# VectorE makes the whole product of state and r; GpSimd leaves the recurrence

**Trace summary.** How to read it: one execution, slowest core, us unless ns; L and a number is a source line. 1 busy time by engine, 2 the same in 40 slices (tenths; PEclk the granted TensorE clock), 3 DMA queues, 4 the chain that set the end, 5 groups by cost and what they waited for, 6 DMA issues and landing times.

```text
span 1795.0 us, 19587 instructions
## 1 busy us (share of the span) xinstructions
PE 1538.0 (86%) x6272; PEld 1004.9 (56%) x6272; DVE 1167.5 (65%) x2648; ACT 597.3 (33%) x1126; POOL 397.0 (22%) x259
## 2 busy tenths in 40 slices
PE   7766899889998899888999889988998889988485
PEld 5644576546654575545755466555765557554232
DVE  2895369843996449963698538974499636984131
ACT  1101225412444125432244224541255223541162
POOL 3240122222221222212222212222222122221001
PEclk9878999999999999999999999999999999999698
DMA  8332243125331262222532253312722234312500
GB/s 321 90 94 54 52 96 89 53 54 96 82 88 37 42 130 76 71 41 68 105 83 59 54 90 85 91 38 41 135 71 71 41 78 96 93 47 41 77 1 12
DMA packets 69449, 136.46 MB, mean 76 GB/s; under 512 B 7392, under 2 KB 46560, under 8 KB 68064
## 3 DMA queue, kind: packets, MB, share of 16 engines
q1 hardware_dynamic: 69344, 135.08, 32.6%
HBM read 116.20 MB, written 18.86 MB: 75 GB/s over the span
## 4 chain that ended last, share of the span: by engine, by line
PE 38%; DVE 29%; issue 22%; POOL 5%; ACT 5%; DVEq 0%; POOLq 0%; ACTq 0%
PE ps L821 15%; DVE S L665 8%; PE ps L828 7%; DVE xab L712 6%; DVE AB L660 6%; PE ps L967 4%; DVE S L674 3%; PE ps L930 3%; PE ps L872 2%; POOL S L380 2%; PE ps L949 2%; ACT PT L490 1%; PE ps L836 1%; POOL at_t L397 1%; PE ps L899 1%
## 5 line engine op out<-in xcount | busy, mean ns | idle before, releaser
L665 DVE TENSOR_TENSOR_SCAN S<-wT,s,AB 128x256 f32<-128x256 f32 x512 | 345.2, 736 | 17.0 <-DVE AB L660 2.9
L380 POOL TENSOR_TENSOR S<-S,rT 128x512 f32<-128x512 f32 (+1 forms) x128 | 209.2, 1634 | 606.7 <-DVE S L665 567.3
L930 PE MATMUL ps<-S,pick 128*128 128x256 f32 x1024 | 264.6, 404 | 49.9 <-POOL S L380 49.9
L483 ACT ACTIVATE xab<-xab,nmax 128x256 f32<-128x256 f32 x512 | 218.3, 498 | 241.0 <-DVE nmax L712 241.0
L930 PEld LDWEIGHTS ps<-S,pick 128*128 128x128 f32 x1024 | 195.6, 198 | 137.7 <-issue 100.5
L967 PE MATMUL ps<-PT,vaug_t 128*32 128x512 f32 x512 | 243.6, 598 | 3.5 <-ACT sx_t L479 2.3
L712 DVE CUSTOM_DVE_ANT_0 xab<-ps,sx_t 128x256 f32<-128x256 f32 x512 | 185.7, 418 | 62.0 <-PE ps L949 35.8
L626 DVE SCALAR_TENSOR_TENSOR xab<-ps,vec,sx_t 128x256 f32<-128x256 f32 x160 | 68.3, 478 | 173.6 <-PE ps L872 173.6
L660 DVE TENSOR_TENSOR AB<-AB,kT 128x1020 f32<-128x1020 f32 x128 | 172.4, 1347 | 2.5 <-ACT wT L465 2.1
L490 ACT COPY PT<-ps 128x1024 f32<-128x1024 f32 x128 | 128.7, 1005 | 118.9 <-PE ps L967 118.5
L949 PE MATMUL ps<-ident,xab 128*128 128x128 f32 x1024 | 135.5, 275 | 35.7 <-ACT PT L490 34.4
(11 more groups left out here) (135 smaller groups left out, 2010.2 us busy)
## 6 DMA issues: line engine op xcount, KB each, us to landing
AB<-v_scratch SPq DMA_DIRECT2D x128, 512.0 KB
Q<-q_scratch SPq DMA_DIRECT2D x64, 256.0 KB, 10.3
K<-k_scratch SPq DMA_DIRECT2D x64, 128.0 KB, 4.9
x_in_t<-in_x SPq DMA_DIRECT2D x8, 512.0 KB, 3.6
rT<-in_ctxT SPq DMA_DIRECT2D x8, 512.0 KB, 3.4
q_scratch<-kT SPq DMA_DIRECT2D x8, 512.0 KB, 3.0
q_scratch<-rT SPq DMA_DIRECT2D x8, 512.0 KB, 3.2
out_y<-at_t SPq DMA_DIRECT2D x8, 512.0 KB, 2.8
```

The lines of the kernel that those rows point to most:

```text
L380: gp.tensor_tensor(state, state, rT[:, c:c + 1, :].to_broadcast([P, dl, T]), ALU.mult).then_inc(sem["y_low"], 1)
L483: ins = sc.activation(SM[:, (i + 1) % 2, h, :], SM[:, (i + 1) % 2, h, :], ACT.Exp, scale=-1.0, bias=nmax[:, i % 2, h:h + 1])
L665: ins = vv.tensor_tensor_scan(S[:, u % 2, k, :], wT[:, c, :], AB[:, u % NAB, k, :], begin[:, k:k + 1], ALU.mult, ALU.add)
L930: ins = mm(out, pick[:, HS - 1 - dd:HS - 1 - dd + P], S[:, u % 2, k, :], start=False, stop=(dd == HS - 1))
```

**Old kernel.**

| | before |
|---|---|
| median of 3 runs | 1799.7 us (1795.38 to 1800.46) |
| the profiled execution | 1796.69 us, span 1795.0 us |
| TensorE busy | 1538.0 us (86%) |
| VectorE busy | 1167.5 us (65%) |
| ScalarE busy | 597.3 us (33%) |
| GpSimd busy | 397.0 us (22%) |
| granted TensorE clock, mean | 0.963 |

**Reference program.**

```python
u = faaaa[None, :, :, None]

def step(s, rkvw):
    r_t, k_t, v_t, w_t = rkvw
    a = k_t[:, :, :, None] * v_t[:, :, None, :]
    out = jnp.einsum('bhk,bhkd->bhd', r_t, u * a + s)
    return (a + w_t[:, :, :, None] * s, out)
xs = tuple((jnp.moveaxis(t, 1, 0) for t in (r, k, v, w)))
_, outs = jax.lax.scan(step, s0, xs)
```

```python
scores = jnp.einsum('bkgld,bksd->bkgls', q, k) * scale
scores = scores + encoder_attention_mask[:, :, None, :, :]
attn = jax.nn.softmax(scores, axis=-1)
out = jnp.einsum('bkgls,bksd->bkgld', attn, v)
```

**Modification.** VectorE multiplies all four columns of a unit by r in one instruction. The split of the scans into two signalled parts goes, so that one signal per unit comes after the fourth scan, and VectorE waits for that signal before it multiplies (before, it waited for the signal of the scans of its own share, which ran first). GpSimd's instruction, its semaphore `y_low` and the waits for it on TensorE and SyncE go. GpSimd's other work stays.

```diff
-DL = {True: 1, False: 2}
...
-    ruk=1, bonus_ps=1, bonus=1, scan=2 * UNITS, y=UNITS, y_low=UNITS, red=UNITS, att=C,
+    ruk=1, bonus_ps=1, bonus=1, scan=UNITS, y=UNITS, red=UNITS, att=C,
...
-                    if past(b, "scan", 2 * (u - NAB + 1)):
-                        sp.wait_ge(sem["scan"], count(b, "scan", 2 * (u - NAB + 1)))
+                    if past(b, "scan", u - NAB + 1):
+                        sp.wait_ge(sem["scan"], count(b, "scan", u - NAB + 1))
...
                     sp.wait_ge(sem["y"], count(b, "y", UNITS))
-                    alone()
-                    sp.wait_ge(sem["y_low"], count(b, "y_low", UNITS))
                     alone()
...
-                    dl = DL[a is None]
-
-                    pool.wait_ge(sem["proj"], count(b, "proj", RS + 1))
-                    for u in range(UNITS):
-                        pool.wait_ge(sem["scan"], count(b, "scan", 2 * u + 2))
-                        state, c = S[:, u % 2, 0:dl, :], u // NQ
-                        gp.tensor_tensor(state, state, rT[:, c:c + 1, :].to_broadcast([P, dl, T]),
-                                         ALU.mult).then_inc(sem["y_low"], 1)
...
-            def recurrence(b, u, dl):
+            def recurrence(b, u):
...
-                for part in (range(dl, DH), range(dl)):
-                    for k in part:
-                        ins = vv.tensor_tensor_scan(S[:, u % 2, k, :], wT[:, c, :], AB[:, u % NAB, k, :],
-                                                    begin[:, k:k + 1], ALU.mult, ALU.add)
-                    ins.then_inc(sem["scan"], 1)
-
-            def times_r(b, u, dl):
+                for k in range(DH):
+                    ins = vv.tensor_tensor_scan(S[:, u % 2, k, :], wT[:, c, :], AB[:, u % NAB, k, :],
+                                                begin[:, k:k + 1], ALU.mult, ALU.add)
+                ins.then_inc(sem["scan"], 1)
+
+            def times_r(b, u):
 
                 c = u // NQ
-                dve.wait_ge(sem["scan"], count(b, "scan", 2 * u + 1))
-                state = S[:, u % 2, dl:DH, :]
-                vv.tensor_tensor(state, state, rT[:, c:c + 1, :].to_broadcast([P, DH - dl, T]),
+                dve.wait_ge(sem["scan"], count(b, "scan", u + 1))
+                state = S[:, u % 2, :, :]
+                vv.tensor_tensor(state, state, rT[:, c:c + 1, :].to_broadcast([P, DH, T]),
                                  ALU.mult).then_inc(sem["y"], 1)
...
                 pe.wait_ge(sem["y"], count(b, "y", u + 1))
-                pe.wait_ge(sem["y_low"], count(b, "y_low", u + 1))
```

More of the change, by code:

```diff
@@ L636, in before @@
                 dve.wait_ge(sem["proj"], count(b, "proj", WS + 1))
-                recurrence(b, 0, DL[a is None])
+                recurrence(b, 0)
                 dve.wait_ge(sem["proj"], count(b, "proj", RS + 1))
@@ L647, in gates @@
                 vv.tensor_tensor(tok_fm, fm["D"], vT[:], ALU.mult).then_inc(sem["bonus"], 1)
-                recurrence(b, 1, DL[a is None])
+                recurrence(b, 1)
                 dve.wait_ge(sem["proj"], count(b, "proj", GS + 1))
@@ L741, in body @@
                         if 2 <= i < UNITS:
-                            recurrence(b, i, DL[a is None])
+                            recurrence(b, i)
                         if i < UNITS:
-                            times_r(b, i, DL[a is None])
+                            times_r(b, i)
                         if i == 0:
```

**Outcome.** New time over old: 1.0318, so slower.

| | before | after |
|---|---|---|
| median | 1797.54 us (4 runs, 1793.09 to 1800.46) | 1854.2 us (4 runs, 1851.68 to 1857.02) |
| span of the profiled execution | 1795.0 us | 1853.2 us |
| VectorE busy | 1167.5 us | 1230.6 us |
| GpSimd busy | 397.0 us | 187.7 us |
| granted TensorE clock, mean | 0.963 | 0.957 |

The changed kernel is slower: ratio 1.0318, 95% interval 1.0289 to 1.0347. The page of after has these lines (chain by engine, then groups: busy us, mean ns | idle before); they answer to the earlier trace rows.

A forecast was written before the change was run, and what follows sets the result against it. The prediction took VectorE to bound the steps with attention: 70 - 4 + 10 - 8, about 68 us more, with a little for lost pipelining, gives 1870 us, 8 times in 10 within 1842 to 1890; slower 0.96.

The forecast's parts named there:

- VectorE sets the pace in the steps: In the twenty steps VectorE runs without a hole; L660's 6% of the chain makes some 94 of its 128 units.
- counter-argument: GpSimd's product stretches scans and product with k (50 us), TensorE has slack, only 20 us paid: 1770 us; faster given 0.02.
- the term of 10 us for such units: In the 34 or so units where TensorE holds the chain, the longer VectorE step overtakes part of that: plus 10 us.
- 0.75 us more per unit: In VectorE-led units, 0.55 us for the longer product with r plus 0.2 for awaiting its last scan; times 94, 70 us.
- The first sequence pays about 0.47 us a unit: In the first sequence GpSimd had only one column, so each unit pays less than 0.75 us: minus 4 us.
- 8 us less where TensorE waits for GpSimd: At some 20 places, such as an iteration's last unit, TensorE starts about 0.4 us sooner: minus 8 us.

**Why the prediction came out right, and where its terms were off.**

**The main cause.** The kernel went from 1797.5 to 1854.2 us because VectorE's product with r got longer. In the steps that run a unit of recurrence beside a unit of attention, VectorE is the engine that a step waits for, and the change gives it 512 more elements per partition to multiply in each. The product grew from 0.67 to 1.23 us. The step grew from 5.89 to 6.48 us in the six iterations of the loop and from 5.80 to 6.48 in the second, and the recurrences of the seven iterations with attention by 64.2 us. With only one more column moved to VectorE and everything else left, the step was 6.16 us and the recurrences grew by 29.4. With GpSimd's product taken away and VectorE's left short (the kernel then took 1792.6 us), the step stayed at 5.89 us: the cost is in the longer product and not in GpSimd's absence.

**"VectorE sets the pace in the steps."** Right, and more so than the prediction said. It took from a chain share of 6% that VectorE leads in 94 of 128 units and TensorE in 34. The steps show VectorE behind the first unit of every iteration with attention: in one recurrence of the loop VectorE was busy for 100.97 of 104.72 us before and for 110.03 of 113.68 after, and its usual steps agree within 0.02 us. Only at the first unit did it wait for TensorE, 0.46 us before and 1.46 after (the lines stand below, at the counter-argument), and the step behind it still grew from 8.07 to 8.60 us. So no unit paid visibly less because TensorE led it, and the term of 10 us for such units has nothing behind it; a share rounded to whole per cents is a poor counter of units.

**"0.75 us more per unit."** Too high: a loop step grew by 0.59 us. The product's part, 0.55 us, was right (0.56). The wait for its own last scan was put at 0.2 us and measured 0.12: the product now begins 0.03 us after the scans' end, where it had begun 0.09 ahead of it. The prediction had taken the gap between the product with k and the scans, 0.12 us, as the price of any such wait. But that gap held a register instruction too. The second iteration, in which counts are constants and no register is needed, had a gap of 0.03 us before the change already, and its step grew by 0.68, which is 0.56 and 0.12.

**The term that was missing.** The change gave back 0.09 us in each loop step: the gap between the product with k and the scans fell from 0.12 to 0.03 us, as VectorE no longer computes a register there for a wait against a loop counter (15 such register instructions per iteration before, 1 after). Counted by one per unit, the scans' semaphore seems to share its register values with waits for other semaphores of 16 per sequence; that they are shared is inferred. With only the counting by two put back, the gap was 0.12 us again, the step 6.57, and the kernel took 1873.5 us instead of 1854.2. These medians were taken on different occasions; their ratios to the kernel before are 1.0416 and 1.0318. By the profiles 10.3 us of the difference lie in the recurrences and 6.5 behind them, where the clock was lower more often.

**"The first sequence pays about 0.47 us a unit."** Wrong in outcome: its recurrence went from 91.6 to 91.8 us. The change does add 0.29 us of product and 0.12 of wait there, and with GpSimd's product merely taken out the step was 4.69 us and the changed kernel's is 5.10. But before, the two engines held each other up for some 0.42 us a step: GpSimd's product of 256 elements fell on VectorE's product with k, which then took 1.74 instead of 1.21 us, or on the scans, 3.02 instead of 2.68. That contention went with GpSimd's instruction and paid for the longer product. The prediction looked for contention in a usual step with attention, found none that VectorE paid for, and was right for those. With GpSimd loaded with unrelated work in the changed kernel, the first iteration's steps grew by 0.53 us and those with attention by nothing. This is what the Trainium skill says in "SBUF — State Buffer", section "Who interferes with whom": a VectorE instruction with two SBUF inputs contends with a GpSimd instruction that reads SBUF, and one with at most one SBUF input does not, outside the 2-port performance modes. The trace agrees in the product with k (two SBUF tiles, 1.74 against 1.21 us) and in the attention's instruction, which reads PSUM and one SBUF tile and took 0.42 us either way.

**"8 us less where TensorE waits for GpSimd."** About right for one place, too high in their number. At the last unit of a loop iteration the time from the scans' end to TensorE's first sum fell from 1.86 to 1.32 us, 0.54 and not 0.4. But that paid only at the last units: over all eight, with 0.26 in the first and 0.83 in the second, it is 4.3 us, where the prediction counted some 20 places. In the steps before them VectorE's length decides, and there GpSimd's leaving alone gave nothing (5.89 us either way). The 6.4 us saved behind the recurrences is another measure: it counts from the end of VectorE's product, which itself comes 0.56 us later. At an equal clock of 0.98 such a stretch took 102.16 us instead of 103.50.

**The sum.** Predicted +68 us on the measured median before, that is 70 - 4 + 10 - 8; the spans show 64.2 in the iterations with attention, 0.2 in the first, 0.2 ahead of it and 6.4 less behind the recurrences: +58.2, and +56.7 by the medians. That the forecast came this near is luck in part: too few units (94 for 112) at too high a price (0.75 for 0.59 us) gave 70 us, near the right product, while the extra 10 us for units led by TensorE did not exist. The first sequence's cost was paid by ended contention.

**The strongest counter-argument** (GpSimd stretches the scans from 670 to a mean of 736 ns and the product with k from 1,220 to 1,347, 50 us together, so that the change would win) was wrong in size, and one of its two readings was wrong. The 670 ns is a quarter of the 2.68 us that four scans take together, and scans overlap: one alone lasts about 727 ns, also where GpSimd has no product to make. All scans of the changed kernel (min, median, max in ns):

```profile
L654 DVE TENSOR_TENSOR_SCAN S<-wT,s,AB x512: 721/727/753, 53.1 to 1658.1; 128x256 f32<-128x256 f32 x171
```

So of the 736 ns only some 4 come from GpSimd's product (the mean is 732 without it), all of them in the first iteration. The product with k is stretched indeed, but mostly by another instruction of GpSimd, the addition of `xab` and `xnT_t`, which the change leaves in place. It runs over the first unit's product with k in every iteration, before and after, and the mean stayed at 1,322 ns. No run took the addition out; but in the second iteration after the change, where it had begun 0.77 us ahead of the product with k and not 0.27, that product took 2.47 us and not 2.98. Before, then after, at the start of an iteration of the loop:

```profile
663.79 2.17 POOL L372 TENSOR_TENSOR xab<-xab,xnT_t 128x1024 f32<-128x1024 f32 x1 [3.89 <-DVE xab L626]
664.06 2.98 DVE L660 TENSOR_TENSOR AB<-AB,kT 128x1020 f32<-128x1020 f32 x1 [0.34 <-ACT wT L465]
...
670.79 2.68 DVE L641 SCALAR_TENSOR_TENSOR tok<-rT,vec,kT 128x256 f32<-128x256 f32 x4 [0.94 <-ACT rT L469]
670.92 1.48 POOL L380 TENSOR_TENSOR S<-S,rT 128x512 f32<-128x512 f32 x1 [4.96 <-ACT rT L469]
673.93 0.42 DVE L712 CUSTOM_DVE_ANT_0 xab<-ps,sx_t 128x256 f32<-128x256 f32 x1 [0.46 <-PE ps L938]
```

```profile
678.08 2.17 POOL L369 TENSOR_TENSOR xab<-xab,xnT_t 128x1024 f32<-128x1024 f32 x1 [3.89 <-DVE xab L616]
678.35 2.98 DVE L650 TENSOR_TENSOR AB<-AB,kT 128x1020 f32<-128x1020 f32 x1 [0.34 <-ACT wT L455]
...
685.08 1.67 DVE L631 SCALAR_TENSOR_TENSOR tok<-rT,vec,kT 128x256 f32<-128x256 f32 x4 [0.95 <-ACT rT L459]
688.21 0.42 DVE L701 CUSTOM_DVE_ANT_0 xab<-ps,sx_t 128x256 f32<-128x256 f32 x1 [1.46 <-PE ps L926]
```

The same lines show the one place in an iteration with attention where GpSimd's product did hold VectorE up: the four instructions that make `tok` took 2.68 us under it and 1.67 without, and 1.67 too with GpSimd's product alone taken out. The 1.0 us gained was worth nothing, because VectorE's next instruction waits there for TensorE (0.46 us before, 1.46 after). Taking GpSimd's product out won 5.7 us of recurrence, all in the first iteration.

**What to carry to other kernels.**

Price a move between engines by the step of the engine that sets the pace: here 0.56 us of added product, times 112 units, is 63 of the 64 us by which the recurrences with attention grew, and the idle time that GpSimd gained gave nothing back in these steps. To count the steps that an engine leads, compare the lengths of steps in the timeline rather than divide a rounded share of the chain. When waits against loop counters stand right ahead of a critical instruction, look at whether a register has to be computed between them: counting the scans' semaphore by one and not by two per unit was worth 0.09 us a step here. And take the undisturbed length of an instruction from a single one: a quarter of four that overlap is shorter than any of them (670 against 727 ns), and the difference looks like contention.

**What the runs showed of the hardware that was not expected.**

- A VectorE instruction began 0.08 or 0.09 us ahead of its predecessor's recorded end without a wait on it, 0.03 us after that end with a wait, and 0.12 us after it with a register instruction between wait and instruction.
- When GpSimd's multiplication of 256 elements per partition met VectorE's product with k in the first iteration before the change, which of the two lost changed from step to step: in one GpSimd took 1.35 us and the product 1.74, in the next GpSimd took 2.48, the product 1.21 and the four scans behind it 3.02 instead of 2.68.
- GpSimd's addition of 1,024 elements per partition (2.17 us) ran over VectorE's product with k at the first unit of an iteration, before and after the change, and that product took 2.98 us there and 1.21 elsewhere.
- In stretches behind the recurrence of the kernel before, of the same work, the granted clock averaged 0.95, 0.97 or 0.98, and they took 106.7, 105.0 and 103.4 us. The clock was at 1.00 all through the recurrence ahead of each of them. Five such stretches at 106.7 instead of 103.4 us would make 16 us, more than a small change is worth. What decided between them stays open.
